# Moving twelve key copies from the end of stage one into the attention loop's first steps

## The edit

The third dozen leaves stage one. Nine of its copies (head groups 0 to 2) are issued by SyncE at the loop's start, where it did nothing before, and three (group 3) in the second half-block, after the last rest of y is saved and before that half-block's queries are loaded. They have a semaphore of their own, `kst_mid`, which TensorE waits for before the scores of the ninth unit (k = 8); its wait before the loop now asks for two dozens.

```diff
+        kst_mid = sem("kst_mid")
...
-def stack_keys(eng, v, i, signal):
+def stack_keys(eng, v, i, signal, groups=range(G)):
 
     cols = bass.ds(i * (2 * CH * P), 2 * CH * P)
-    for g in range(G):
+    for g in groups:
         for s, part in enumerate(("k_hi", "k_lo", "k_hi")):
             eng.dma_start(v["kst"][32 * s:32 * s + 32, g, cols], v[part][32 * g:32 * g + 32, cols]).then_inc(signal, 16)
...
             rest(1)
             queries(2)
-            keys(2)
             rest(2)
             queries(3)
             sp.wait_ge(qhi_ready, NCH)
             save_queries(sp, v, 1, 0)
...
                     if isinstance(qb, int) and qb == 0:
                         if bg == 0:
-
+                            stack_keys(sp, v, NCH // 2 - 2, v["kst_mid"], range(G - 1))
                             continue
                         sp.wait_ge(q_out[bg], 32)
                     sp.wait_ge(by_q_ready, 8 * su)
                     load_rel_queries(sp, v, qb, bg)
...
                     if su == 1:
                         sp.wait_ge(rest_added, 1)
                         save_rest(sp, v, NCH // 2 - 1, v["y_last"])
+                        stack_keys(sp, v, NCH // 2 - 2, v["kst_mid"], range(G - 1, G))
                     wait(sp, scores_ready, 8 * (su - 1))
                     if su == 1:
                         sp.wait_ge(nat_out[0], 64)
                         sp.wait_ge(nat_out[1], 64)
                     load_queries(sp, v, qb, bg)
                     if su == 1:
                         stack_keys(sp, v, NCH // 2 - 1, v["kst_last"])
...
                 if k % 2 == 0:
                     pe.wait_ge(by_q_ready, UNITS * qb + k + 2)
+                if qb == 0 and S * k == (NCH - 4) * CH * P:
+                    pe.wait_ge(v["kst_mid"], 16 * PARTS * G)
...
-            pe.wait_ge(v["kst_in"], 16 * PARTS * G * (NCH // 2 - 1))
+            pe.wait_ge(v["kst_in"], 16 * PARTS * G * (NCH // 2 - 2))
             scores(0, 0)
             loop(pe, body)
```

## The program it belongs to

```python
xn = _layernorm(x, axis=-1)
q, k, v = (proj(xn, W, b) for W, b in ...)      # (16, 16 heads, 256, 8)
rpk, rpv = rel_k[idx], rel_v[idx]               # idx = clip(key - query, -128, 128) + 128
content = einsum('bhqd,bhkd->bhqk', q, k)
relative = einsum('bhqd,qkd->bhqk', q, rpk)
w = softmax((content + relative) / sqrt(8))
att = einsum('bhqk,bhkd->bhqd', w, v) + einsum('bhqk,qkd->bhqd', w, rpv)
h = relu(xn @ quant(W1).T + b1)
out = x + att @ Wo.T + bo + h @ quant(W2).T + b2
```

## Where the time went without the edit

| | |
|---|---|
| median of 3 runs | 437.96 us (436.62 to 439.86) |
| profiled execution, its own time | 436.47 us |
| its span | 434.6 us |
| TensorE busy | 394.6 us (91%) |
| VectorE busy | 388.1 us (89%) |
| ScalarE busy | 380.0 us (87%) |
| GpSimd busy | 333.9 us (77%) |
| mean granted TensorE clock | 0.988 |

### Its profile

One profiled execution on the slowest core, in us unless ns is written; L12 is line 12 of the kernel. 1 busy time (PEld: TensorE's weight loads), 2 busy tenths in 40 slices (PEclk: granted clock), 3 DMA queues, 4 the chain that ended last, 5 costly groups with the idle time before them and its releaser, 6 DMA issues.

```text
span 434.6 us, 24609 instructions
## 1 busy us (share of the span) xinstructions
PE 394.6 (91%) x10334; PEld 329.1 (76%) x10334; DVE 388.1 (89%) x690; ACT 380.0 (87%) x751; POOL 333.9 (77%) x410
## 2 busy tenths in 40 slices
PE   0899999098999999999999999999999999999965
PEld 0355565087888888888888888888888888788855
DVE  5988978068998899999999999999999989899896
ACT  2898898059999999999999999999999999999830
POOL 8668768046776878888888888898888888888670
PEclk9999999689999999999999999999999999999999
DMA  6665745853211525243434526352424432542697
GB/s 138 182 181 141 110 91 129 190 89 113 47 51 38 103 48 95 63 82 75 72 81 70 102 42 103 68 96 56 86 62 81 88 56 61 84 92 68 111 232 197
DMA packets 154070, 42.09 MB, mean 97 GB/s; under 512 B 117824, under 2 KB 151144, under 8 KB 153832
## 3 DMA queue, kind: packets, MB, share of 16 engines
q1 hardware_dynamic: 142736, 37.89, 42.7%
q10 hardware_dynamic: 11224, 2.62, 2.9%
HBM read 21.09 MB, written 16.27 MB: 86 GB/s over the span
## 4 chain that ended last, share of the span: by engine, by line
PE 68%; DVE 7%; issue 3%; ACT 1%; POOL 1%; DVEq 0%; POOLq 0%; ACTq 0%
PE ps_s L1090 13%; PE ps_s L1205 12%; PE ps_s L1085 12%; PE ps_o L1107 12%; PE ps_t L1196 10%; PE ps_r L1133 7%; DVE mcol L1360 2%; DVE mx L1316 2%; DVE big L1320 1%; PE ps_s L1180 1%; PE ps_r L254 1%; POOL big L945 1%; DVE own L1328 1%; DVE xr L1402 1%; ACT big L1280 0%
## 5 line engine op out<-in xcount | busy, mean ns | idle before, releaser
L945 POOL TENSOR_TENSOR big<-p,big 128x512 f16<-128x512 f32 x128 | 148.3, 1159 | 52.1 <-ACT big L1280 48.5
L1085 PE MATMUL ps_s<-qbd,kst 96*128 96x128 f16 x1024 | 99.5, 219 | 11.3 <-PEq L318 10.8
L1090 PE MATMUL ps_s<-by_q_room,e 96*128 96x64 f16 x2048 | 103.4, 192 | 0.9 <-issue 0.9
L1360 DVE TENSOR_REDUCE mcol<-ps_t 128x4 bf16<-128x512 bf16 x128 | 88.0, 687 | 15.5 <-PE ps_t L1196 14.0
L1236 ACT ACTIVATE xr<-ps_s 128x512 bf16<-128x512 f32 x128 | 83.7, 654 | 18.6 <-PE ps_s L1090 17.8
L1320 DVE TENSOR_TENSOR big<-ps_y,big 128x512 f16<-128x512 f32 x128 | 88.3, 690 | 1.3 <-ACT big L1280 0.2
L291 POOL COPY by_q_room<-qrel 96x256 uint32<-96x256 uint32 x128 | 78.6, 630 | 12.6 <-POOLq L318 9.9
L1316 DVE TENSOR_TENSOR mx<-xr,ps_s 128x512 bf16<-128x512 bf16 x128 | 86.8, 678 | 1.3 <-PE ps_s L1090 0.7
L1090 PEld LDWEIGHTS ps_s<-by_q_room,e 96*128 96x128 f16 x2048 | 85.5, 97 | 1.3 <-issue 1.0
L1258 ACT ACTIVATE ps_y<-ps_s 128x512 f32<-128x512 f32 x128 | 82.4, 644 | 2.5 <-DVE big L1320 1.7
L1280 ACT ACTIVATE big<-ps_y 128x512 f16<-128x512 f32 x128 | 83.7, 654 | 0.0
(11 more groups left out here) (135 smaller groups left out, 499.6 us busy)
## 6 DMA issues: line engine op xcount, KB each, us to landing
rel_dram<-xr SPq DMA_DIRECT2D x30, 256.0 KB, 2.5
xr<-rel_dram SPq DMA_DIRECT2D x60, 128.0 KB, 3.7
kst<-big SPq DMA_DIRECT2D x48, 64.0 KB, 2.1
qrel<-qr_dram SPq DMA_DIRECT2D x192, 16.0 KB
qbd<-q_dram SPq DMA_DIRECT2D x192, 16.0 KB
y_dram<-big SPq DMA_DIRECT2D x4, 512.0 KB, 3.0
big<-y_dram SPq DMA_DIRECT2D x4, 512.0 KB, 6.6
attT<-relv_dram SPq DMA_DIRECT2D x1, 1536.0 KB, 6.6
```

What stands on the lines that cost most here:

```text
L945: nc.gpsimd.tensor_tensor(probs[:, k // 8, 1, 1, k % 8, :], p32[:, k % 2, 1, :], probs[:, k // 8, 0, 1, k % 8, :], ALU.subtract).then_inc( ...
L1085: nc.tensor.matmul(bank[:, P * g:P * g + P], kst[:, g, S * k + P * kh:S * k + P * kh + P], rhs, start=(g == 0), stop=False, skip_group_che ...
L1090: ins = nc.tensor.matmul(bank.rearrange("p (h q j) -> p h q j", q=Q0, j=J)[:, :, q, :], e4[:, first:first + P], rhs.rearrange("p (h j) -> ...
L1360: nc.vector.tensor_reduce(mcol[:, k % 2, :], ps_tb, X_AXIS, ALU.max).then_inc(mcol_ready, 1)
```

## On the chip

Change in run time: -1.2%.

The changed kernel takes 432.73 us (median of 6 runs, 430.18 to 434.0) against 437.82 us before (6 runs, 436.4 to 439.86): 5.1 us less, ratio 0.9882, 95% interval 0.9843 to 0.9922. The profiled execution took 433.3 us, its span is 431.2 us. The forecast of 429.6 us had the direction and its range held the time, but the gain is 5.1 us and not 8.3, and a ratio of 0.981 lies outside the interval. Faster by over 1%, the outcome to which the forecast gave 0.87, is met by the median (1.2%), but the interval reaches to 0.8%. All times here are of executions in the chip's fast state; one of the second set of the changed kernel, 435.16 us, fell in its slower state and is left out.

A forecast was written before the change was run, and what follows sets the result against it. The prediction took SyncE's list to bound the kernel where the change acts. It summed 8.3 us (earlier block end) + 1 (clock) - 1 (waiting) = 8.3 us gained, so 429.6 us, range 426.5 to 434.0.

The forecast's parts named there:

- Faster by over 1%: Outcome for the whole kernel's time, given chance 0.87; within 1% had 0.10 and slower 0.03.
- the end of stage one moves by 8.3 us: At stage one's end: without the twelve key copies in SyncE's list the block closes some 8.3 us earlier, the loop too.
- nine copies take about 6.5 us to issue there: At the loop's start: SyncE issues the nine moved key copies in about 6.5 us, until 84.5 or 85.
- the loads of the residue queries follow at 84.5 or 85 us: In SyncE's loop list: residue query loads, 4.33 us long, come directly after the nine copies.
- the loss is looked for at the ninth unit, 1 us of it,: At the ninth unit, scores at about 100 us: query loads land near 99; 1 us of waiting allowed.
- the clock gives back 1 us: Behind stage one's end: a shorter rest keeps TensorE's granted clock, so sixteen matmuls take 1.06 us, not 1.81; about 1 us.
- The strongest way to slower: Moved dozen keeps 9.34 us, delays query loads; engines stall 9 to 10 us at the ninth unit; about 439 us; slower 0.03.

## Looking back

### Why the prediction was right on the direction and over half again too large on the gain

The forecast was 429.6 us: 8.3 us from stage one's earlier end, 1 us from TensorE's clock, less 1 us of waiting at the ninth unit. Measured were 432.73 us, 5.1 less than before.

**The cause of the outcome.** Before, TensorE, VectorE and GpSimd stood idle for some 10 us at the end of stage one, because the block closes only when SyncE has issued its whole list, and twelve key copies of 9.34 us stood in it. Without them TensorE's first scores come 8.31 us earlier (86.89 to 78.58 us). Of this, 2.5 us is lost again by the seventh unit, because SyncE now issues nine of these copies first in the loop, and everything behind them in its one list comes late. Those two numbers give 5.8 us, beside 5.1 us measured on the median. With the twelve copies left out of both places (units 8 to 11 read the keys of units 0 to 3) the 429.07 us were 3.2 us below the changed kernel run on the same chip (432.3), and of the loop's lead only 0.37 us and not 2.5 was lost at that place. Of the 3.5 us by which that kernel's lead at the seventh unit is larger, 1.4 us came ahead of it, from an earlier start and a clock that did not fall, and 2.1 us from the list. No run put the copies at another place of the loop's list.

**That the end of stage one moves by 8.3 us** was right, and to the point: 8.31 us measured. It was read from the idle time that the block's end released and from SyncE's queue, which filled that time; SyncE was forecast to be through at about 78.0 us and was at 77.98.

**That nine copies take about 6.5 us to issue there** was the step that failed. They took 12.06. The forecast's figure is near the mean of the last dozen (8.51 us for twelve, 0.71 each) and leaves out what stands ahead of the nine: SyncE's save of the residue queries (the queries in the layout from which the relative scores are made), 512 KB in small pieces (ScalarE's save of the same kind moved 4112 packets for its 512 KB), issued 2 us earlier and 8.1 us in landing. One copy was held up for 5.61 us, until 84.00 us, and the save landed at 84.35. Before, the same save was the last of stage one, and SyncE had nothing to issue for the next 5 us, so whatever it held up cost nothing. With that save issued by ScalarE instead the nine copies took 6.19 us, as forecast, and no engine waited for SyncE's list in the loop's first units. That kernel still took 432.2 us, since ScalarE then held stage one open for 3 us longer with its two saves (5.86 us of issue). The forecast also let the loads of the residue queries follow at 84.5 or 85 us, but they wait for the saves to land: even with no key copies ahead of them they began at 86.10 us.

**That the loss is looked for at the ninth unit, 1 us of it,** was the second miss. The forecast followed SyncE's list only to the keys and queries of the ninth unit and the last dozen of keys. But the list also holds the save of the last rest of y (the feed-forward part's result, kept in DRAM), for which ScalarE waits in the fifth unit before it writes over its place; the wait is in the code, and the forecast priced only the issue of that save (0.35 us). It was issued at 95.17 us, landed at 98.6, and ScalarE stood for 2.39 us, until its piece at 98.70. TensorE did not wait for the moved dozen at all. With y saved first, ScalarE's wait was gone, but GpSimd then came late with its copies of the residue queries (3.68 us idle before the first), TensorE stood 2.21 us for it and 0.77 us for the ninth unit's queries, and the lead at the tenth unit was 5.8 us all the same; the time of 431.51 us is not clearly below 432.3. So the wait for y was only the first of three, all set by one list.

**That the clock gives back 1 us** was not borne out in the profiled execution: the sixteen matmuls of 1.81 us took 1.88, with a granted clock of 0.60 in 80 to 82.5 us. With y saved first, and with the copies left out, TensorE rested for 2.80 and 1.92 us there, the clock stayed at 1.00 through 77.5 to 85 us, and the lead grew by 0.6 us over the first two units. The gain exists in some executions only, and is 0.6 us and not 1.

**The strongest way to slower**, that the moved dozen delays the query loads and the ninth unit by 9 to 10 us, had the right mechanism, a list that comes late, at the wrong size and place: 2.5 us, at the fifth unit.

**What stays open.** Between the 21st and the last unit the lead of the profiled pair drifted from 5.8 to 3.3 us, with steps both ways; the largest, 1.07 us at the 124th unit, stands behind a stop of TensorE of 1.21 us for which the trace names no releaser. The other kernels drifted too, up (5.8 to 6.8 us with y first) and down (9.3 to 6.9 us with the copies left out). The granted clock was 1.00 there in the pair, so it is not the cause, and the runs give none. The six executions of the changed kernel differ by up to 3.8 us, so that a difference of 1 us between two kernels is not told by six runs each.

### What to carry to other kernels

An engine that only issues transfers has a single list. To move part of it out of a barrier's way gains what the barrier waited, less what the moved part does to everything behind it in its new place, so follow every later entry of the list to whoever waits for it, not only the moved one. The cost of an issue is read with what stands ahead of it: a copy that takes 0.59 us in a quiet queue took 5.61 us behind a large save of small pieces (whether the size of the pieces matters was not tested). A wait taken away at one place is worth only the distance to the next wait on the same chain, as with y saved first, which took away 2.39 us of waiting and gained nothing that could be told.

### What the runs showed of the hardware

- The hold-up of an issue belonged to the queue and not to the DMA engines: with the large save moved from SyncE's queue to ScalarE's, the first key copy took 0.53 us to issue (5.61 us with the save in SyncE's queue), while the DMA share of the window 80 to 82.5 us was 1.21 against 1.53 and its traffic 204 against 193 GB/s. The copy's data landed hardly sooner, at 85.57 us against 85.87: what went was the hold-up of the entries behind it. The two saves together took ScalarE's queue 5.86 us to issue, where one alone had taken 0.37. In the changed kernel the held-up issue ended at 84.00 us and the save ahead of it landed at 84.35.
- After rests of nearly the same length TensorE's granted clock fell in some executions and stayed in others. At the end of stage one it fell to the lower level after a rest of 2.53 us in the changed kernel (0.60 on the mean of 80 to 82.5 us) and stayed at 1.00 after the longer one of 2.80 us with y first. After 1.8 and 1.9 us behind ScalarE's wait in the fifth unit it stayed at 1.00 in one execution of the changed kernel and was at 0.50 through 100 to 105 us in another, which lost 1.9 us more.
